# A transformer kernel: ScalarE's order of work within a half step, and weights prepared inside half steps

**Trace summary.** The page is one execution under the profiler, slowest core; times in us unless marked ns, Lnnn a source line. Parts: engine busy times, 40 slices in busy tenths (PEclk is TensorE's granted clock), DMA queues, the critical chain, the costliest instruction groups (busy, mean ns, idle before and its releaser), DMA issues. The chain is left out here.

```text
span 2000.3 us, 51383 instructions
## 1 busy us (share of the span) xinstructions
PE 1715.0 (86%) x18608; PEld 1330.4 (67%) x18608; DVE 1536.5 (77%) x2890; ACT 1349.0 (67%) x2486; POOL 1457.2 (73%) x1497
## 2 busy tenths in 40 slices
PE   6844899988999988999888999988999988999984
PEld 2322677767777767777767777767777777777773
DVE  5985878877878868878778878777778788788754
ACT  4012777677777777687777787777776776777862
POOL 2947887777787777787867778867877877877730
PEclk8976999999999999999999999999999999999997
DMA  4000211011211011211111211101210110210110
GB/s 128 0 0 11 64 36 38 24 38 33 81 38 34 24 39 36 77 38 34 35 28 36 77 38 34 37 26 36 87 36 26 37 35 25 59 35 24 35 31 29
DMA packets 48083, 78.92 MB, mean 39 GB/s; under 512 B 13428, under 2 KB 32258, under 8 KB 47810
## 3 DMA queue, kind: packets, MB, share of 16 engines
q1 hardware_dynamic: 47938, 76.94, 13.4%
HBM read 25.80 MB, written 1.05 MB: 13 GB/s over the span
## 5 line engine op out<-in xcount | busy, mean ns | idle before, releaser
L856 POOL TENSOR_TENSOR kq<-kq,inv 128x512 f32<-128x512 f32 x384 | 393.9, 1047 | 36.7 <-DVE inv L1296 36.6
L1270 DVE TENSOR_TENSOR kq<-PS,turn_tab 128x1024 f32<-128x1024 f32 x192 | 235.1, 1224 | 202.9 <-PE PS L938 187.0
L843 POOL TENSOR_TENSOR kq<-kq,kq_sin 128x512 f32<-128x512 f32 x192 | 244.9, 1275 | 129.7 <-DVE kq_sin L1270 129.7
L936 PE MATMUL PS<-w_hi,x_hi 128*128 128x512 f32 x576 | 270.3, 469 | 53.1 <-DVE w_lo L1437 28.0
L849 POOL TENSOR_TENSOR sqr<-sqr 128x512 f32<-128x512 f32 x192 | 245.1, 1278 | 83.9 <-ACT sqr L1124 80.7
L941 PE MATMUL PS<-ident,kq 128*128 128x128 f32 x1536 | 231.6, 279 | 70.1 <-ACT pT L1158 61.9
L941 PEld LDWEIGHTS PS<-ident,kq 128*128 128x128 f32 x1536 | 179.8, 143 | 147.3 <-issue 80.5
L1124 ACT ACTIVATE sqr<-PS 128x512 f32<-128x512 f32 x384 | 207.5, 592 | 59.0 <-DVE kq_sin L1270 56.7
L844 POOL TENSOR_TENSOR kq<-kq,kq_sin 128x512 f32<-128x512 f32 x192 | 244.7, 1274 | 0.0
L1135 ACT ACTIVATE kT<-PS 128x512 f32<-128x512 f32 x192 | 115.5, 602 | 189.7 <-PE PS L941 189.6
L1270 DVE TENSOR_TENSOR kq_sin<-PS,turn_tab 128x1024 f32<-128x1024 f32 x192 | 233.3, 1215 | 0.0
(11 more groups left out here) (140 smaller groups left out, 3574.4 us busy)
## 6 DMA issues: line engine op xcount, KB each, us to landing
vs<-vn SPq DMA_DIRECT2D x96, 384.0 KB, 3.8
vs<-vn SPq DMA_DIRECT2D x94, 128.0 KB, 3.1
wkq<-in_Wqkv SPq DMA_DIRECT2D x12, 512.0 KB, 6.1
rope_in<-in_rope SPq DMA_DIRECT2D x48, 128.0 KB, 3.7
w_v<-in_Wqkv SPq DMA_DIRECT2D x6, 512.0 KB, 8.0
w_o<-in_Wo SPq DMA_DIRECT2D x6, 512.0 KB, 5.1
w<-in_W SPq DMA_DIRECT2D x6, 341.0 KB, 5.0
X<-in_x SPq DMA_DIRECT2D x2, 512.0 KB, 5.2
```

The costliest lines, as they stand in the source:

```text
L843: nc.gpsimd.tensor_tensor(whole[:, :, 0:HALF], whole[:, :, 0:HALF], sines[:, :, HALF:DH], ALU.add)
L856: nc.gpsimd.tensor_tensor(part, part, by.unsqueeze(2).to_broadcast([P, 8, DH]), ALU.mult).then_inc(hat, 1)
L936: nc.tensor.matmul(bank(b), hi, w_hi[:, columns], start=True, stop=False)
L1270: return nc.vector.tensor_tensor(dst, src, wide(turn_tab[a.par][:, n, c, :]), ALU.mult)
```

**Timings so far.**

- time, median of 3 runs: 2003.21 us (2003.06 to 2005.4)
- profiled execution: time / span of the trace: 2002.12 / 2000.3 us
- PE busy: 1715.0 us, 86%
- DVE busy: 1536.5 us, 77%
- POOL busy: 1457.2 us, 73%
- ACT busy: 1349.0 us, 67%
- granted PE clock, mean: 0.966 of full speed
- DMA queue of the kernel: 13.4% of 16 engines

**Computes.**

```python
for i in range(6):                         # layers
    x = attn_layer(shift_tokens(x), Wqkv[i], q_scale[i], k_scale[i], Wo[i]) + x
    x = ffn_layer(shift_tokens(x), ln_g[i], ln_b[i], W1[i], b1[i], W2[i], b2[i]) + x

def attn_layer(x, Wqkv, qs, ksc, Wo):      # 16 heads of 64
    q, k, v = split(x @ Wqkv)              # Wqkv: 128 x 3072
    q, k = l2norm(q) * qs, l2norm(k) * ksc
    q, k = rotary(q), rotary(k)
    # windows of 32 queries look at their own and the previous window's 32 keys
    return softmax(8 * q k^T + mask) v @ Wo

def ffn_layer(x, ...):                     # hidden width 341
    a, gate = split(layernorm(x) @ W1 + b1)
    return (a * gelu(gate)) @ W2 + b2
```

**Modification.** ACT: both exponentials of a tile come together, in the first half step ahead of the layer norm's `xnT`, with the load of the Gelu table moved up behind them; the second copy of keys (`kT`) is ahead of the squares of keys; in first half steps the copies of `pT` and `o_T` alternate and stand ahead of the keys' halo copy. Weights: the next layer's key and query weights are rounded (ACT) and split (DVE) inside the last half step of the layer before, and those of the values are rounded at the end of the layer's third half step and split in its fourth, behind DVE's turning of the keys. The loop over a layer's pairs is shortened by one quad, which is written out. The functions `rest_of_kq`, `rest_of_v` and the rounding are as before, moved.

```diff
-    def run(engine, step, round_kq=None, round_v=None):
+    def run(engine, step):
...
         def first_pairs(l):
-            if round_kq is not None:
-                round_kq(l)
             both(l * POS, 0)
-            step(Tile(l * POS + 1, 0, 1))
-            if round_v is not None:
-                round_v(l)
-            step(Tile(l * POS + 1, 1, 1))
-
-        step(Tile(-1, 1))
+            step(Tile(l * POS + 1, 0, 1), round_v=l)
+            step(Tile(l * POS + 1, 1, 1), split_v=l)
+
+        step(Tile(-1, 1), new_kq=0)
         first_pairs(0)
-        quad(2)
-        with engine.Fori(2, POS // 2) as n:
+        for n in range(1, POS // 2 - 1):
             quad(n * 2)
+        quad(POS - 2, new_kq=1)
         with engine.Fori(1, DEPTH - 1) as l:
             first_pairs(l)
-            with engine.Fori(1, POS // 2) as n:
+            with engine.Fori(1, POS // 2 - 1) as n:
                 quad(l * POS + n * 2)
+            quad(l * POS + POS - 2, new_kq=l + 1)
         first_pairs(DEPTH - 1)
...
@@ ACT @@
             def probabilities(t, half):
+                wait(act, pv_done, t.index * 2 - 1 + half)
                 act.wait_ge(pt_done, t.index * 2 + half + 1)
...
                     keys_out(t, 0)
                     queries_out(t, 0)
+                    keys_out(t, 1)
                 if a.live:
                     wait(act, ss_done, a.index)
                     act.wait_ge(k_turned, a.index + 1)
                     for j in range(2):
                         squares(0, j, k_squared)
                 if t.live:
-                    keys_out(t, 1)
                     queries_out(t, 1)
...
                 if t.live:
                     exponential(t, 0)
+                    exponential(t, 1)
                 if a.seq == 0 and f.live:
+                    wait(act, gelu_warmed, f.pair)
+                    nc.scalar.activation(warm[:, 1:2], warm[:, 1:2], ACT.Gelu, scale=0.0).then_inc(gelu_warmed, 1)
                     act.wait_ge(xn_turned, f.pair + 1)
                     wait(act, last_done, f.pair)
                     nc.scalar.activation(xnT[:, :], bank(LN_BANK)[:, TWO:2 * TWO], ACT.Identity,
                                          scale=col(g_all, f.layer), bias=col(b_all, f.layer)).then_inc(xnT_ready, 1)
+                if new_kq is not None:
+                    round_keys_queries(new_kq)
                 if t.live:
-                    exponential(t, 1)
-                if a.seq == 0 and f.live:
-                    wait(act, gelu_warmed, f.pair)
-                    nc.scalar.activation(warm[:, 1:2], warm[:, 1:2], ACT.Gelu, scale=0.0).then_inc(gelu_warmed, 1)
-                if t.live:
...
+                    values_out(t)
                     act.wait_ge(s_done, t.index * 2 + 2)
-                if o.live:
-                    if o.seq == 0:
+                if a.seq == 0:
+                    if t.live:
+                        probabilities(t, 0)
+                    if o.live:
                         wait(act, wo_done, o.pair)
+                        outputs(o, 0)
+                    if t.live:
+                        probabilities(t, 1)
+                    if o.live:
+                        outputs(o, 1)
+                elif o.live:
                     outputs(o, 0)
                     outputs(o, 1)
                 if t.live:
                     nc.scalar.activation(kT[t.seq][:, :, 0:WIN], kT[t.seq][:, :, P:P + WIN], ACT.Copy,
                                          scale=col(first, t.lag(-2).pos)).then_inc(k_halo, 1)
-                    wait(act, pv_done, t.index * 2)
+                if a.seq == 1 and t.live:
                     probabilities(t, 0)
                     probabilities(t, 1)
...
+                if round_v is not None:
+                    round_values(round_v)
...
@@ DVE, in step @@
                     turn_keys(a, 0, 1, kq_sin[:, 0]).then_inc(k_turned, 1)
+                if split_v is not None:
+                    rest_of_v(split_v)
                 if a.live:
                     dve.wait_ge(q_done, a.index * 2 + 2)
...
                     nc.vector.tensor_tensor(pn[:, 8:BLOCKS, :], exponents(1), over_keys(1, er),
                                             ALU.mult).then_inc(p_ready[1], 1)
+                if new_kq is not None:
+                    rest_of_kq(new_kq)
```

More of the change, by code:

```diff
@@ L669, in phase_two, with both, quad @@
     TWO = 2 * P
-    def run(engine, step, round_kq=None, round_v=None):
-        def both(pair, par=None):
+    def run(engine, step):
+        def both(pair, par=None, **last):
             step(Tile(pair, 0, par))
-            step(Tile(pair, 1, par))
-        def quad(pair):
+            step(Tile(pair, 1, par), **last)
+        def quad(pair, **last):
             both(pair, 0)
-            both(pair + 1, 1)
+            both(pair + 1, 1, **last)
         def first_pairs(l):
-            if round_kq is not None:
-                round_kq(l)
             both(l * POS, 0)
-            step(Tile(l * POS + 1, 0, 1))
-            if round_v is not None:
-                round_v(l)
-            step(Tile(l * POS + 1, 1, 1))
-        step(Tile(-1, 1))
+            step(Tile(l * POS + 1, 0, 1), round_v=l)
+            step(Tile(l * POS + 1, 1, 1), split_v=l)
+        step(Tile(-1, 1), new_kq=0)
         first_pairs(0)
-        quad(2)
-        with engine.Fori(2, POS // 2) as n:
+        for n in range(1, POS // 2 - 1):
             quad(n * 2)
+        quad(POS - 2, new_kq=1)
         with engine.Fori(1, DEPTH - 1) as l:
             first_pairs(l)
-            with engine.Fori(1, POS // 2) as n:
+            with engine.Fori(1, POS // 2 - 1) as n:
                 quad(l * POS + n * 2)
+            quad(l * POS + POS - 2, new_kq=l + 1)
         first_pairs(DEPTH - 1)
@@ L857, in normalise, with step @@
                                             ALU.mult).then_inc(hat, 1)
-            def step(a):
+            def step(a, new_kq=None, round_v=None, split_v=None):
                 nxt, m, t = a.lag(-1), a.lag(2), a.lag(3)
@@ L1152, in exponential, with values_out @@
                 nc.scalar.activation(e, e, ACT.Exp).then_inc(exp_done, 1)
+            def values_out(t):
+                wait(act, v_halo[t.seq], t.pair * 16)
+                for half in range(2):
+                    act.wait_ge(v_done, t.index * 2 + half + 1)
+                    nc.scalar.activation(vn[t.seq][:, half * BANK:(half + 1) * BANK], bank(half),
+                                         ACT.Copy).then_inc(v_out, 1)
             def probabilities(t, half):
+                wait(act, pv_done, t.index * 2 - 1 + half)
                 act.wait_ge(pt_done, t.index * 2 + half + 1)
@@ L1166, in gelu, with round_chunk, round_keys_queries, round_values @@
                                             bias=col(b1_all[0:m, 1, c, :], f.layer))
-            def step(a):
+            def round_chunk(l, chunk):
+                nc.scalar.activation(w_hi[:, chunk * BANK:(chunk + 1) * BANK], weights(chunk),
+                                     ACT.Copy).then_inc(w_rounded, 1)
+            def round_keys_queries(l):
+                act.wait_ge(wkq_in, (l + 1) * 32)
+                wait(act, k_done, l * (2 * ROWS))
+                for chunk in range(2):
+                    round_chunk(l, chunk)
+                wait(act, q_done, l * (2 * ROWS))
+                for chunk in range(2, 4):
+                    round_chunk(l, chunk)
+            def round_values(l):
+                act.wait_ge(wv_in, (l + 1) * 16)
+                wait(act, v_done, l * (2 * ROWS))
+                for chunk in range(4, W_CHUNKS):
+                    round_chunk(l, chunk)
+            def step(a, new_kq=None, round_v=None, split_v=None):
                 t, o = a.lag(3), a.lag(4)
@@ L1229, in step @@
                     last.then_inc(gelu_done, 1)
[L1231 to L1250, removed]
+                if round_v is not None:
+                    round_values(round_v)
+            run(nc.scalar, step)
         @block.vector
@@ L1367, in add_hidden, with rest_of_weights, rest_of_kq, rest_of_v @@
                 last.then_inc(x_ready, 1)
-            def step(a):
+            def rest_of_weights(l, chunks, done):
+                wait(dve, done, l * (2 * ROWS))
+                for chunk in chunks:
+                    s = slice(chunk * BANK, (chunk + 1) * BANK)
+                    dve.wait_ge(w_rounded, l * W_CHUNKS + chunk + 1)
+                    nc.vector.tensor_tensor(w_lo[:, s], weights(chunk), w_hi[:, s].bitcast(F32),
+                                            ALU.subtract).then_inc(w_split, 1)
+            def rest_of_kq(l):
+                rest_of_weights(l, range(2), k_done)
+                rest_of_weights(l, range(2, 4), q_done)
+            def rest_of_v(l):
+                rest_of_weights(l, range(4, W_CHUNKS), v_done)
+            def step(a, new_kq=None, round_v=None, split_v=None):
                 t, w, f, g = a.lag(3), a.back(2), a.back(3), a.back(3)
```

(1 more changed line is left out.)

**After the run.** Faster: a run takes 3.0% less time than it did.

| | before | after |
|---|---|---|
| time, median of 4 runs each, same chip | 2003.13 us (2002.3 to 2005.4) | 1943.95 us (1942.43 to 1945.88) |
| ratio | | 0.9704, 95% interval 0.9692 to 0.9717 |
| span of the trace | 2000.3 us | 1942.1 us |

The account below looks back on a forecast made before the run. No engine is full: a ring through all engines binds the six layers, PE busiest at 86% but stopped by late in-order neighbours. Savings of 43 + 16 + 22 = 81 us off 2003.2 us gave 1922 us, range 1895 to 1955 us.

Parts of the forecast that it names:

- ACT now starts those copies about 2 us earlier: In every pair, ACT's pT copies, for which PE waits 1.29 us, start earlier; 0.9 us a pair, 43 us.
- 3.2 us a layer, 16 us: At five layer starts, PE's stop for DVE's split shrinks as key and query weight work moves earlier; 16 us.
- about 4.9 us are lost: Fourth half step of a layer: DVE's late values' weights lose 4.9 us; three quarters saved over six layers, 22 us.
- the split falls into DVE's wait for the queries: Fourth half step of a layer: the values' weights' split, 1.29 us, put behind the keys, fits DVE's wait for queries.
- xnT, now behind the table load, holds up the feed-forward net: Rival: in 48 pairs the late xnT delays the net, adding 61 us, ending near 2026 us; slower given 0.05.

**Why the prediction was right.**

The forecast was 1922 us with 1895 to 1955 us as its range, and faster with a chance of 0.91; the kernel took 1943.95 us, down from 2003.13 us. Direction and range held. Of the three terms of its sum, 43, 16 and 22 us, the first was too small (60.9 us) and the other two, 38 us, came to nothing together. That the total lies within the range is partly luck: errors of opposite sign stand against each other.

**Main cause of the outcome.** In the first half step of a pair ACT used to idle 2.57 us until PE had turned the layer norm's result, and only behind that did it take the second exponential (0.59 us) and load and warm the Gelu table (1.48 us); copies of values, outputs and probabilities queued behind. The change put this work into the idle. With these two moves alone the old kernel takes 1937.65 us instead of 2005.23 us; with them alone undone the changed kernel takes 1990.63 us. The exponential alone gives 25.5 us, so most of it is the table load. The way from there to the time is the next half step's first copy of keys, which stands behind all of this on ACT and which PE's turning waits for. Against the kernel before it started earlier by 1.15 us in the changed kernel, 0.48 us with the exponential moved alone, 1.78 us with the two moves alone and 2.00 us in the changed kernel with the copies of outputs put first (means of 20 ordinary pairs); the second half step was shorter by 1.26, 0.46, 1.64 and 2.10 us.

**The step "ACT now starts those copies about 2 us earlier", priced at 0.9 us a pair, 43 us.** The mechanism held: the last of those copies ended 2.03 us earlier in the half step (mean of 20 ordinary pairs), PE's wait for the copies of probabilities fell from 61.9 us to 1.9 us, and as the prediction said, the next copy of keys then waits for ACT's gelu: PE's wait for that copy rose from 6.0 us to 39.4 us. The size was off: ACT's order alone, without the weights, took the kernel to 1941.39 us, 60.9 us off. Two things were missed within it. The prediction counted the alternation of the copies of probabilities and outputs as part of the help. It is a loss: with the outputs first, as before, the changed kernel takes 1906.71 us. The second copy of probabilities cannot start before PE's second turn of them; what is put ahead of it is free, and the alternation moved an output copy and the halo copy behind it, ahead of gelu and of the keys' copy. And the prediction gave no price to the keys' copy ahead of the squares. PE's wait ahead of the scores was 57.5 us in 63 waits, for that copy, where only the exponential and the table load were moved; it was 29.9 us in 48 waits, for the queries' copy, in the changed kernel with the outputs first. By the lengths of the half steps this is worth about 25 us; it was not run alone.

**The step "3.2 us a layer, 16 us" for the weights of keys and queries** (rounding and split moved from the layer's start into the half step before). It failed. The last half step of a layer and the first of the next took 41.74 us together with the weights left at the layer's start and 42.01 us with them moved. The prediction took the split's 2.50 us from a place where POOL was idle. In its new place POOL's additions run beside it, and it took 6.01 us, ahead of the norms on DVE. With an instruction of the same size that reads one operand from PSUM (and leaves the rest w_lo at zero) it took 2.47 us, the kernel 1924.40 us instead of 1943.95 us, and the two half steps 38.04 us: 3.7 us a layer less than with the weights left, close to the 3.2 us forecast. So the failed step is the split's duration beside POOL. The Trainium skill, page "SBUF — State Buffer", section "Who interferes with whom", says that a VectorE instruction with two SBUF inputs contends with a GpSimd instruction that reads SBUF, and one with at most one such input, outside the two-port modes, does not. The trace agrees: 1528 ns for the median split of these weights in the changed kernel, beside POOL, 678 ns with the PSUM operand.

**The step "about 4.9 us are lost", three quarters of it in six layers, 22 us, for the weights of values** (rounding at the end of a layer's third half step, split in the fourth behind the turning of keys). DVE's wait for the rounding went, as forecast, but the term was too large for three reasons. First, less was lost: the third and fourth half steps took 38.29 us before against 15.75 + 20.09 = 35.84 us of an ordinary pair, 2.45 us more, since the fourth, which started late, was itself 1.75 us shorter than an ordinary one (18.34 us). (The 1.15 us that the prediction took off is a mean over the turns of keys and of queries; the turn of keys waits 1.65 us in ordinary second half steps.) Second, "the split falls into DVE's wait for the queries" did not hold. That wait was 2.21 us in an ordinary pair before, but the new order on ACT cut it to 1.09 us, and the split took 2.55 us instead of 1.29 us, with POOL's additions beside it at 1.73 and 1.72 us. In the fourth half step DVE goes from the keys to the queries without a wait, and the step is 20.15 - 18.83 = 1.32 us longer than an ordinary one. ACT's rounding, which holds up the keys' copy, is not what sets it: with the copies of outputs put first PE waits 0.92 us there instead of 1.75 us, and the half step takes 20.14 us, the same. Third, the first layer had nothing to gain: its third and fourth half steps took 30.21 us with the order alone and 31.46 us with the weights moved. In the other five the move saves 36.93 - 35.77 = 1.16 us each, so some 4.5 us are left of the 22.

**Where those 4.5 us went.** The layers' ends took 0.27 us more each than with the order alone, 1.4 us in five. Two half steps of the last layer, at the jump of its loop, took 22.31 and 16.71 us in the changed kernel and 18.85 and 15.72 us with the order alone, 4.5 us more; PE idled 1.63 us there without a releaser in the trace. All four kernels run with the weights' part, in which the first layer is written out, show the longer half step there (20.72 to 23.43 us), and the four without it do not (18.47 to 19.94 us). Together they outweigh the saving, and the two traces differ by 0.9 us (1942.1 and 1941.2 us). Why that jump became dearer was not tried.

**The rival "xnT, now behind the table load, holds up the feed-forward net"** did not come true. In an ordinary pair xnT ended at 1078.91 us of the trace, and PE began the net's first matmuls at 1079.91 us, behind its turn of probabilities. On the mean of 20 ordinary pairs xnT began 10.26 us after the start of its half step before and 10.25 us after the change: the table load fits into the wait.

**What to carry to other kernels.**

On an engine that works in order, look for an instruction that waits for another engine and move ahead of it what is ready, table loads above all; then ask of every piece left behind it which consumer it delays, since a copy put ahead of a waiting one was free here and one put behind it was not (37 us). A wait seen in one half step is not what its removal gives: compare the lengths of whole half steps with and without it, since the next one may catch up. When work is moved, price it by who will be running beside it, not by its duration where it stood, and look again at the wait that is to hide it: another part of the same change may have shortened that wait.

**What the runs showed of the hardware that was not expected.**

A DVE subtraction of 128x512 f32 with both operands in SBUF took 686 ns in the median where POOL was idle and up to 1755 ns beside POOL's additions (at a layer's end of the changed kernel), which themselves went from 1.28 us to 1.73 us; DVE's instruction of the same size with one operand in PSUM took 675 to 686 ns in the same place, and POOL's 1.27 us; an instruction of the subtraction's own kind with one operand in PSUM, the turning of keys and queries (128x1024), took 1.22 us beside POOL and 1.23 us with POOL idle. Both engines are slowed at once, and in every kernel with two operands in SBUF in that place the median was 1528 to 1531 ns. The split of the values' weights was slowed in the same way, from 1.29 us for its two instructions to 2.55 us.

The load of the Gelu table took 1.28 us, and the next instruction on ACT started 0.02 us behind it (1076.95 + 1.28 = 1078.23, then 1078.25 us). The Trainium skill, page "ScalarE: Activation LUTs", section "What ACT_TABLE_LOAD costs", gives about 1283 ns for the load, which agrees, and 1380 ns of draining on top, which no gap ahead of the load or behind it shows here.
